# Expert outputs of a fused AdaLN block: adding DMAs onto x1 in the output tensor instead of an accumulator on chip

### What is the reference?

```
x  = L0_attn_x                                   # [8, 4096, 1024] f32
sa, ca, ga, sb, cb, gb = modulation(silu(c) @ wmod)
h  = layernorm(x) * (1 + ca) + sa
x  = x + ga * layernorm(banded_linear_attention(h @ W_qkv + b_qkv))      # this x is x1
h  = layernorm(x) * (1 + cb) + sb
rw, sel = top_k(h @ router_w + router_b + load_balancer, 2); rw = softmax(rw)
e0 = silu(h @ w1) * (h @ w3) @ w2                        # hidden 4096
e1 = gelu(sym(h) @ c1w + c1b) @ c2w + c2b                # hidden 2048
h2 = layernorm(syn + attn);  h2 = layernorm(h2 + relu(h2 @ f1w + f1b) @ f2w + f2b)
e2 = h2 @ gen_w + gen_b
e3 = gelu(h @ ml_w1 + ml_b1) @ ml_w2 + ml_b2             # hidden 4096
x  = x + gb * sum over the two chosen experts of rw * e  # all four are computed, gates are 0 or rw
```

### What was edited?

The scratch tensor for x1 and the accumulator in SBUF are gone. SyncE stores x1 straight into y. A gated tile is finished on chip with the factor gb and then added by GpSimd onto y in DRAM, by a DMA that adds (256 KB each, 96 for a quarter, 384 in all). Four buffers of 128 x 512 f32 hold the tiles on their way; the engine that writes a buffer waits until the tile four before it has landed. GpSimd issues the additions between the weight loads: before it waits for a ring slot, it issues those tiles whose matmuls end at least two groups before that slot's release, and waits for each tile's VectorE instruction. Tiles with a bias (c2, gen, first part of ml2) now go through ScalarE, which computes gb times output plus the column gb times bias, and then VectorE multiplies by the gate row; tiles without a bias (w2, second part of ml2) take one VectorE instruction. The loads of x1 and the stores of y at a quarter's end are gone.

```diff
-    x1_sc = nc.dram_tensor("x1_sc", [8, 128, 4096], F32, kind="Internal").ap()
-        accs = sbt("acc", [128, 8192])
+        spare = sbt("spare", [128, 9216])
-        gtmp = sbt("gtmp", [128, 2, 512])
+        acc16 = spare[:, :].bitcast(BF16)
+        gtmp = spare[:, 7168:9216].rearrange("p (r t) -> p r t", t=512)
+        bvrow = us[:, :].bitcast(F32)[0:1, 4096:5120].rearrange("o (a b) -> o a b", a=2)
...
+        def out_tile(key):
+            return tiles_out.index(key) if key in tiles_out else 0
+        def free_tile(e, key):
+            j = out_tile(key)
+            if j >= 4:
+                e.wait_ge(S[f"added{j % 4}"], 16 * (j // 4))
+            return gtmp[:, j % 4, :]
...                                                   # tensor: who frees the PSUM bank
-                            p = take("F", key, "dve")
+                            p = take("F", key, "dve" if nm == "w2" or part else "act")
+                            goes_out(key)
-                project("gen", 8, z, "dve", 0, nothing)
+                project("gen", 8, z, "act", 0, nothing)
...                                                   # scalar
-                            s.wait_ge(S["dve"], C.at("dve", (q - 1, "y", 7)))
+                            s.wait_ge(S["dve"], C.at("dve", (q - 1, "ml2", 1, 7, 1, "out")))
+                def out_biased(nm, e):
+                    for fc in range(8):
+                        for n in range(2):
+                            key = (q, nm, 0, fc, n)
+                            tile = free_tile(s, key)
+                            s.wait_ge(S["mm"], C.at("mm", key))
+                            s.activation(tile, P[bank_of[key]][:], AF.Identity,
+                                         bias=dcols[:, DC_BIAS[e] + fc:DC_BIAS[e] + fc + 1],
+                                         scale=dcols[:, DC_GB + fc:DC_GB + fc + 1]).then_inc(
+                                S["act"], sig(key))
+                out_biased("c2", 1)                   # behind m1
+                    if part == 0:                     # behind the first part of ml1
+                        out_biased("gen", 2)
+                        out_biased("ml2", 3)
...                                                   # vector
-                    v.scalar_tensor_tensor(acc[:, fc, half(n)], gtmp[:, g, :],
-                                           dcols[:, DC_GB + fc:DC_GB + fc + 1], acc[:, fc, half(n)],
-                                           ALU.mult, ALU.add)
-                def gate(key, e, bias):
+                def gate(key, e, biased):
+                    if biased:
+                        v.wait_ge(S["act"], C.at("act", key))
+                    else:
+                        tile = free_tile(v, key)
+                        v.wait_ge(S["mm"], C.at("mm", key))
+                    if biased:
+                        tile = gtmp[:, out_tile(key) % 4, :]
+                        v.tensor_mul(tile, tile, grow[:, e, half(n)]).then_inc(
+                            S["dve"], sig(key + ("out",)))
                     else:
+                        v.scalar_tensor_tensor(tile, P[bank_of[key]][:],
+                                               dcols[:, DC_GB + fc:DC_GB + fc + 1],
+                                               grow[:, e, half(n)], ALU.mult, ALU.mult).then_inc(
+                            S["dve"], sig(key + ("out",)))
...                                                   # gpsimd
+            def add_tiles(before):
+                nonlocal added
+                while added < len(tiles_out) and (
+                        before is None or C.at("mm", tiles_out[added]) + 2 <= before):
+                    key = tiles_out[added]
+                    q, _, _, fc, n = key
+                    g.wait_ge(S["x1st"], 16 * (2 * q + n + 1))
+                    g.wait_ge(S["dve"], C.at("dve", key + ("out",)))
+                    g.dma_start(out=y_out[fc * 128:(fc + 1) * 128,
+                                          q * TQ + n * 512:q * TQ + (n + 1) * 512],
+                                in_=gtmp[:, added % 4, :], accum_op=ALU.add).then_inc(
+                        S[f"added{added % 4}"], 16)
+                    added += 1
                 if i >= NSLOT:
-                    g.wait_ge(S["mm"], C.at("mm", ("slot", i - NSLOT)))
+                    freed = C.at("mm", ("slot", i - NSLOT))
+                    add_tiles(freed)
+                    g.wait_ge(S["mm"], freed)
...
+            add_tiles(None)
+            for r in range(4):
+                g.wait_ge(S[f"added{r}"], 4 * len(tiles_out))
...                                                   # sync
-                y.dma_start(out=x1_sc[hh], in_=xzs[:, :]).then_inc(S["x1st"], 16)
+                y.dma_start(out=y_out[:, hh * 512:(hh + 1) * 512].rearrange(
+                    "(fc p) t -> p fc t", p=128), in_=xh[:, :, :]).then_inc(S["x1st"], 16)
-            y.wait_ge(S["m1st"], 16)
-            load_x1(0)
-                for fc in range(8):
-                    y.wait_ge(S["dve"], C.at("dve", (q, "y", fc)))
-                    y.dma_start(out=y_out[fc * 128:(fc + 1) * 128, q * TQ:(q + 1) * TQ],
-                                in_=acc[:, fc, :]).then_inc(S["ystore"], 16)
-                y.wait_ge(S["ystore"], 128 * (q + 1))
-                if q + 1 < NQ:
-                    load_x1(q + 1)
```

More of the change, by code:

```diff
@@ L31 @@
 DC_CAPL, DC_CBPL, DC_GA, DC_GB, DC_GW, DC_GB2 = 0, 8, 16, 24, 32, 40
+DC_BIAS = {1: 48, 2: 56, 3: 64}
 NSLOT = 8
@@ L133, in build_nc @@
         modc = sbt("modc", [128, 48])
-        dcols = sbt("dcols", [128, 48])
+        dcols = sbt("dcols", [128, 72])
         gsign = sbt("gsign", [128, 4, 8])
@@ L160, in build_nc @@
         P = [es.enter_context(nc.psum_tensor(f"p{i}", [128, 512], F32)) for i in range(8)]
-        names = ["mm", "act", "dve", "const", "ystore", "x1load", "h2load0", "h2load1", "x1st", "h2st", "routw"]
-        names += [f"xload{i}" for i in range(4)]
+        names = ["mm", "act", "dve", "const", "h2load0", "h2load1", "x1st", "h2st", "routw"]
+        names += [f"xload{i}" for i in range(4)] + [f"added{i}" for i in range(4)]
         names += [nm + "st" for nm in FUSED] + [nm + "ld" for nm in WHOLE]
@@ L167, in build_nc @@
         C = Counts()
-        acc = accs[:, :].rearrange("p (fc t) -> p fc t", t=1024)
         hbuf = hbufs[:, :].rearrange("p (fc t) -> p fc t", t=1024)
@@ L173, in build_nc @@
         z = xzs[:, :].bitcast(BF16).rearrange("p (fc t) -> p fc t", t=1024)
-        acc16 = accs[:, :].bitcast(BF16)
+        acc16 = spare[:, :].bitcast(BF16)
+        gtmp = spare[:, 7168:9216].rearrange("p (r t) -> p r t", t=512)
         rrow, rrbf = wq[0:1, 0:8], stmp[0:1, 0, 0:8]
-        bvrow, bvrbf = gtmp[0:1, :, :], grow[0:1, 0, :]
+        bvrow = us[:, :].bitcast(F32)[0:1, 4096:5120].rearrange("o (a b) -> o a b", a=2)
+        bvrbf = grow[0:1, 0, :]
         def matrix(flat):
@@ L199, in half @@
             return slice(n * 512, (n + 1) * 512)
-        loads, ringpos = [], {}
+        def out_tile(key):
[5 more added lines that the diff above has]
+            return gtmp[:, j % 4, :]
+        loads, ringpos, tiles_out = [], {}, []
         bank_of = {}
@@ L560, in e0_hidden, with goes_out @@
                             next(work, None)
+                def goes_out(key):
+                    if C.counting:
+                        tiles_out.append(key)
                 def out_stage(nm, part, last_hidden):
@@ L588, in project @@
                             key = (q, nm, first // 8, c, n)
+                            if nm == "gen":
+                                goes_out(key)
                             group(take("F", key, evac), lambda k: w[:, k, off:off + 128],
@@ L868, in ffn @@
                     norm("n1", c)
+                if q == 0:
+                    s.wait_ge(S["dve"], C.at("dve", "bias columns"))
+                out_biased("c2", 1)
                 for c in range(16):
@@ L1109, in vector @@
             gate_column(1, 40, DC_GB)
+            for e, b in ((1, V_C2B), (2, V_GENB), (3, V_MLB2)):
+                v.tensor_mul(dcols[:, DC_BIAS[e]:DC_BIAS[e] + 8], dcols[:, DC_GB:DC_GB + 8],
+                             vecs[:, b, :]).then_inc(S["dve"], sig("bias columns"))
+            v.wait_ge(S["m1st"], 16)
+            done("bias columns")
             def ffn(q):
@@ L1130, in gate @@
-                def gate(key, e, bias):
-                    fc, n = key[3:5]
[L1132 to L1136, removed]
-                        v.wait_ge(S["act"], C.at("act", (q, "grow", e, n)))
[L1138 to L1142, removed]
-                    else:
[L1144 to L1158, removed]
+                seen = set()
+                def gate(key, e, biased):
+                    fc, n = key[3:5]
+                    if biased:
[3 more added lines that the diff above has]
+                        v.wait_ge(S["mm"], C.at("mm", key))
+                    if (e, n) not in seen:
```

(26 more changed lines are left out.)

### Where does the old version spend its time?

The page is one execution under the profiler, slowest core; times in us unless marked ns, Lnnn a source line. Parts: engine busy times, 40 slices in busy tenths (PEclk is TensorE's granted clock), DMA queues, the critical chain, the costliest instruction groups (busy, mean ns, idle before and its releaser), DMA issues.

```text
span 4142.8 us, 54432 instructions; the slowest of 8 cores (4107.5 to 4142.8 us)
## 1 busy us (share of the span) xinstructions
PE 3995.9 (96%) x20052; PEld 1843.5 (44%) x20052; DVE 1361.1 (33%) x2601; ACT 1118.3 (27%) x1724; POOL 314.7 (8%) x598
## 2 busy tenths in 40 slices
PE   4969999999999999999999999999999999999999
PEld 2435444444444444444444444444444444444444
DVE  1313234253141325253142325253134223231342
ACT  2334323232222223232231223233230120032301
POOL 1000100000000000000000000000000000000000
PEclk8989999999999999999999999999999999999999
DMA  9775754534455545434444645433444644334443
GB/s 189 136 153 115 167 90 112 86 108 77 73 96 94 150 82 122 82 107 76 73 76 97 173 82 122 83 102 74 77 74 77 160 87 74 82 72 77 76 77 76
DMA packets 120876, 414.98 MB, mean 100 GB/s; under 512 B 11561, under 2 KB 20141, under 8 KB 117934
## 3 DMA queue, kind: packets, MB, share of 16 engines
q0 software_dynamic: 85536, 318.81, 42.9%
q1 hardware_dynamic: 32256, 83.89, 5.9%
q10 hardware_dynamic: 2830, 8.81, 0.7%
HBM read 637.97 MB, written 50.33 MB: 166 GB/s over the span
## 4 chain that ended last, share of the span: by engine, by line
PE 94%; DMA 5%; issue 0%; POOL 0%; DVE 0%; ACT 0%; DVEq 0%; POOLq 0%; ACTq 0%
PE p L279 53%; PE p L574 27%; PE p L643 5%; PE p L409 5%; DMA wring<-wv 2%; PE p L289 1%; PE p L288 1%; PE p L363 1%; DMA wring<-qT 1%; DMA wring<-eqT 1%; DMA wring<-m_sc 0%; DMA m_sc<-hbuf 0%; DMA wring<-cwo 0%; DMA wring<-w 0%; PE p L439 0%
## 5 line engine op out<-in xcount | busy, mean ns | idle before, releaser
L279 PE MATMUL p<-hbuf,wring 128*128 128x512 bf16 x7680 | 1693.7, 381 | 25.8 <-DMA wring<-w 23.4
L279 PEld LDWEIGHTS p<-hbuf,wring 128*128 128x128 bf16 x7680 | 749.3, 98 | 935.1 <-issue 47.5
L574 PE MATMUL p<-u,wring 128*128 128x512 bf16 x5120 | 1115.2, 379 | 0.0
L574 PEld LDWEIGHTS p<-u,wring 128*128 128x128 bf16 x5120 | 500.2, 98 | 604.9
L827 ACT ACTIVATE u<-p,vecs_s 128x512 bf16<-128x512 f32 x384 | 262.6, 687 | 925.5 <-PE p L279 925.5
L1258 DVE TENSOR_TENSOR u<-stmp,p 128x512 bf16<-128x512 bf16 x256 | 176.0, 688 | 785.7 <-PE p L279 703.7
L851 ACT ACTIVATE stmp<-p 128x512 bf16<-128x512 f32 x256 | 152.8, 597 | 733.3 <-PE p L279 718.1
L279 PE MATMUL p<-xz,wring 128*128 128x512 bf16 x1536 | 332.8, 379 | 0.0
L1141 DVE TENSOR_TENSOR gtmp<-p,grow 128x512 f32<-128x512 f32 x192 | 132.8, 692 | 534.3 <-PE p L574 530.4
L1144 DVE SCALAR_TENSOR_TENSOR gtmp<-p,vecs_s,grow 128x512 f32<-128x512 f32 x192 | 144.2, 751 | 467.7 <-PE p L574 354.4
L1123 DVE SCALAR_TENSOR_TENSOR acc<-gtmp,dcols,acc 128x512 f32<-128x512 f32 x384 | 283.3, 743 | 0.0
(11 more groups left out here) (157 smaller groups left out, 2204.9 us busy)
## 6 DMA issues: line engine op xcount, KB each, us to landing
wring<-w POOLq DMA_DIRECT2D x192, 512.0 KB, 7.2
wring<-ml POOLq DMA_DIRECT2D x128, 512.0 KB, 5.2
wring<-m_sc POOLq DMA_DIRECT2D x80, 512.0 KB, 3.7
wring<-f POOLq DMA_DIRECT2D x64, 512.0 KB, 5.2
wring<-c POOLq DMA_DIRECT2D x40, 512.0 KB, 5.3
xz<-x_fm SPq DMA_DIRECT2D x32, 512.0 KB, 7.0
wring<-wv POOLq DMA_DIRECT2D x32, 512.0 KB, 11.7
x_sc<-xz SPq DMA_DIRECT2D x8, 2048.0 KB, 7.5
```

What stands on the lines that cost most here:

```text
L279: m = t.matmul(p[:, cols], lhs(k), rhs(k), start=k == 0, stop=k == n - 1)
L574: m = t.matmul(p[:], w[:, k, :], u[:, k, half(n)], start=k == 0, stop=k == 15)
```

### How long did it take before?

| | |
|---|---|
| time, median of 3 runs | 4146.12 us |
| lowest run | 4142.71 us |
| span of the profiled execution, slowest core (4) | 4142.8 us |
| spans of all cores | 4107.5 to 4142.8 us |
| mean granted TensorE clock | 0.987 to 0.990 |
| busy: PE / DVE / ACT / POOL | 3995.9 / 1361.1 / 1118.3 / 314.7 us (96 / 33 / 27 / 8%) |
| HBM read / written | 637.97 / 50.33 MB |

### What was expected?

The prediction took TensorE to bound the kernel. Its terms summed as 4146 - 3 (head) + 10 (gen) + 1 (end) = 4154 us, range 4138 to 4220 us.

### Did it help?

The kernel now needs 1.6% more time.

| | before | after |
|---|---|---|
| time, median (4 runs each) | 4144.41 us | 4213.1 us |
| ratio to before, 95% interval | | 1.0164 [1.0144, 1.0185] |
| span of the profiled execution, slowest core | 4142.8 us | 4212.3 us |
| PE busy | 3995.9 us | 4011.4 us |
| span less PE busy | 146.9 us | 200.9 us |

A forecast was written before the change was run, and what follows sets the result against it.

The forecast's parts named there:

- The way to a much slower kernel: Output stages: additions several times dearer than plain stores, 5 us each; 24 stages lose 15 us each, some 4500 us; slower 0.11.
- Removing accumulator, reload and y stores gives nothing back: Output stages: VectorE's addition into the accumulator, the x1 reload and y stores are off TensorE's path; removal directly gains nothing.
- An addition costs 1.5 to 2.4 us of all 16 DMA engines: GpSimd's weight queue: each 256 KB addition also reads its destination, so 1.5 to 2.4 us against 0.8 for a plain transfer.
- DMA does not starve the output stages of weights: Output stages: 5.9 to 7.7 us of DMA per 7.0 us of TensorE, carried by eight weight slots some 50 us ahead.
- Gen, the stage with only eight matmuls a group: Four gen stages: 16 tiles in 28 us through four buffers, PSUM banks absorbing some 7 us; 10 us lost together.
- The head wins 3 us: Head of the kernel: one 4 MB reload of x1 no longer competes with weight loads; 3 us gained.
- The end: After the final tile: an addition in DRAM stands where the last y store left 3 us behind; perhaps 1 us longer.

### Why was the prediction half right: the price of an addition and the path of the matmuls held, gen and the setup did not?

**The main cause.** The change costs 69 us (4213.1 against 4144.4 us, ratio 1.0164 [1.0144, 1.0185]), nearly all of it in two places, both of them waits that it added. First, tiles go to DRAM through only four buffers. In the gen stage a group of eight matmuls takes 1.73 us, and a tile needs about 9 us to land, so four buffers are used up in 6.9 us; gen took 33 to 36 us in each quarter instead of 27.6 us. With eight buffers and nothing else changed gen took 27.6 us again, the waits of TensorE on tile buffers fell from 32.6 to 5.4 us, and the ratio from 1.0164 to 1.0098 [1.006, 1.0137]. Second, a wait of VectorE for a 4 MB store, put at the end of the setup because the tile buffers share that store's memory, stopped VectorE for 26.5 us and TensorE for 19.4 us. With the wait moved to VectorE's first write of a buffer and nothing else changed the 19.4 us were gone and the ratio was 1.0121 [1.0086, 1.0155]. With both changes at once it was 1.0021 [0.998, 1.0062]. So additions in DRAM in place of an accumulator cost this kernel about nothing once both waits are gone.

**The time fell into the range by luck.** The forecast was 4154 us, 8 us over the kernel before, in a range of 4138 to 4220 us. The loss was 69 us, over eight times as large. One of the two waits that made it was sized at 10 us, and the other was not seen. The way to a much slower kernel that was named, additions of 5 us of all DMA engines each, did not come true either.

**Removing accumulator, reload and y stores gives nothing back: right.** VectorE's busy time fell from 1361.1 to 1108.7 us and the span did not follow, as TensorE sets the path. In the stage of the first part of ml2 the last quarter took 55.2 us of solid matmuls before and after.

**An addition costs 1.5 to 2.4 us of all 16 DMA engines: right.** The software queue, which carries weight loads and additions, took 42.9% of 4142.8 us before and 59.1% of 4212.3 us after: (2489 - 1777)/384 = 1.85 us a tile, if weight loads cost what they did. With the additions replaced by plain stores it took 50.7% of 4171.9 us, hence 0.88 us a tile on the same assumption. By this estimate an addition costs 2.1 times a store of the same bytes. All queues together took 63.9% of the span, where 62 to 70% were forecast. The Trainium skill, in "Collectives: The Full Stack", section "The bandwidth ceiling: the fold count and why AG ≠ RS ≠ AR", explains for the reduce step of a ring collective that an add in the DMA engines needs two source reads, hence two descriptors for a chunk where a copy has one, and that such a step runs at about half the rate. The trace of this kernel fits: 144 packets a tile, (140832 - 85536)/384, against 80 for a plain store, (116256 - 85536)/384, beside the 2.1 times.

**DMA does not starve the output stages of weights, as eight slots of weights are loaded ahead: right.** The DMA share was 1.00 in the last gen and 1.06 in the first part of ml2 behind it, against 0.47 in both before, and TensorE's waits for the w1/w3 weights did not grow (23.4 us before, 19.4 us after). Weight slots were reloaded 11.8 us after their issue there instead of 5.1 us, and eight slots cover that.

**Gen, the stage with only eight matmuls a group, loses 2 to 3 us a quarter: the step that failed by size.** It lost 5.7, 6.3, 7.9 and 8.3 us, 28 us together, with a few more in the stages behind it. The mechanism was named, four buffers against the landing time. The landing time too was about right (forecast at 8 to 10 us behind a load; 8.7 us over all tiles, 8.9 us in the last gen). What was wrong was to let the four PSUM banks absorb nearly all of the delay. The delay recurs with each turn of four tiles, and the banks absorb it once: a turn takes the landing time and some 2.5 us for ScalarE, VectorE and GpSimd, about 11 us for four tiles (11.4 us between the seventh and the eleventh tile of the third quarter's gen), where four groups of matmuls take 6.9 us. Sixteen tiles are four turns, and the last three wait for a buffer. Worked out from these figures, an estimate is 3 x (11.4 - 6.9) = 13.5 us of delay, less the 6.9 us of work that four banks hold, 6.6 us a quarter. The banks hid the first part, and TensorE paid for the rest.

**The head wins 3 us: wrong in sign.** The sum looked at the loads that the change took away and not at the wait that it put into VectorE's program. Waits for weights did fall by 4 us, but the wait for the store cost TensorE 19.4 us. The cause was in the new kernel: a wait at the end of VectorE's setup, `v.wait_ge(S["m1st"], 16)`, for a store whose source the memory map had placed under the new buffers. The shortened diff does not show that line.

**The end: 1 us longer was forecast, and it is 5 to 6.** From the last matmul to the end of the span it was 5.2 us before, 10.9 us after and 9.8 us with the wait moved and eight buffers. The last tile's VectorE instruction and its issue on GpSimd take until 2.2 us after the last matmul; then 8.6 us pass in the changed kernel, where the tile DMAs of the last stage landed 4.1 us (median) after their issue began. The DMA row of the last 62 us in 40 slices (each digit tenths of busy share) ends in three empty ones of 1.55 us:

```profile
DMA  8580779584564838284754838193755748192000
```

In steps of 1 us the last traffic lies before 4207 us, and the span ends at 4212.3 us. With plain stores in place of the additions the last traffic lies before 4164 us and the span ends at 4171.9 us, a tail of 11.9 us. So neither the addition nor any transfer fills the last 5 to 8 us. Before, with SyncE's store last, traffic ran until 4142 us, within 1 us of the end. The runs do not show what the kernel waits for in that time; that stays open.

**A term that was missing: the clock.** TensorE was busy 15 us longer for the same matmuls. During the stall behind the setup, which began at 443 us, the granted clock fell from 1.00 to 0.50 of full speed at 444 us, from 2.4 to 1.2 GHz. It came back only at 468 us, 5 us after the matmuls had resumed. The first sixteen matmuls on hbuf after the stall took 5.54 us and the next sixteen 3.62 us (start, length):

```profile
464.07 5.54 PE L290 MATMUL p<-hbuf,wring 128*128 128x512 bf16 x16
...
470.09 3.62 PE L290 MATMUL p<-hbuf,wring 128*128 128x512 bf16 x16
```

That stall thus brought some 2.5 us of slower matmuls, half of those 5 us. The waits for tile buffers brought more: in the last gen the mean granted clock was 0.90 against 1.00, and with eight buffers alone PE busy fell by 8 us, to 4003.3 us. With the wait moved as well it was 3996.9 us, against 3995.9 us before the change. With the wait moved alone it was 4016.1 us, not less than the 4011.4 us of the changed kernel, so single traces do not split the 15 us exactly between the two. But a stall cost more than its length: 54 us of idle time came with 15 us of slower matmuls.

### What carries over to other kernels?

Size a ring of buffers that a DMA empties by the shortest stage that fills it: buffers times the time from one tile to the next must exceed the landing time under load plus the steps of the engines ahead of it; a few banks in front absorb one delay and not one in every turn. When a diff gives a buffer new memory, look for the wait that the old tenant brings with it, and put it ahead of the first write and not ahead of the program. Full DMA engines (share near 1.0 for 80 us here) are no loss in themselves while what is in flight covers the longer landing times: with eight buffers the last gen took 27.6 us though its tiles landed after 12.7 us (median).

### What did the runs show of the hardware that was not expected?

The HBM counters of the page do not show the destination that an adding DMA reads. With additions and with plain stores in their place the page gives the same 621.19 MB read and 134.22 MB written, where 384 destinations of 256 KB would be 101 MB. The additions show only in the packets (144 a tile against 80), in the queue's share (59.1% against 50.7%) and on GpSimd, whose issue of one took 903 ns on average against 541 ns for a plain store.
